# The projections of x moved from step 6 to step 7 of a quad in an attention and mixture-of-experts layer

**Profiler page.** One profiled execution on the slowest core, in us unless ns is written; L12 is line 12 of the kernel. 1 busy time (PEld: TensorE's weight loads), 2 busy tenths in 40 slices (PEclk: granted clock), 3 DMA queues, 4 the chain that ended last, 5 costly groups with the idle time before them and its releaser, 6 DMA issues.

```text
span 737.0 us, 16592 instructions
## 1 busy us (share of the span) xinstructions
PE 657.8 (89%) x4593; PEld 318.0 (43%) x4594; DVE 552.2 (75%) x1272; ACT 427.5 (58%) x973; POOL 268.9 (36%) x402
## 2 busy tenths in 40 slices
PE   1899999999999999999999999996979899978880
PEld 1242333343333433434333333332568676756660
DVE  4965776879979988987997997973666566765763
ACT  1055767767766766666766676675342354554552
POOL 3123213312343145243433234215053255554553
PEclk9999999999999999999999999998898999998985
DMA  4366675454243333333234324202320123443321
GB/s 79 71 148 134 128 149 121 90 119 98 48 85 85 76 75 77 65 87 87 50 64 106 73 47 82 63 3 58 100 59 22 48 81 106 115 121 104 114 88 71
DMA packets 161854, 62.65 MB, mean 85 GB/s; under 512 B 110586, under 2 KB 155516, under 8 KB 161808
## 3 DMA queue, kind: packets, MB, share of 16 engines
q1 hardware_dynamic: 152960, 46.46, 29.0%
q0 software_dynamic: 5648, 13.26, 5.9%
q10 hardware_dynamic: 3200, 2.36, 1.0%
HBM read 38.04 MB, written 24.26 MB: 85 GB/s over the span
## 4 chain that ended last, share of the span: by engine, by line
PE 72%; issue 6%; DVE 6%; ACT 5%; DMA 5%; POOL 2%; another core or an unknown queue 2%; SPq 1%; ACTq 0%; POOLq 0%; DVEq 0%
PE scoreB L986 16%; PE pvp L1006 16%; PE scoreA L972 14%; PE scoreB L1515 3%; ACT prob L883 3%; DVE mx L916 3%; PE shared L525 3%; PE scoreA L1492 2%; PE pvp L1502 2%; PE shared L514 2%; PE scoreB L1443 2%; PE scoreA L1494 2%; PE scoreA L1493 1%; DMA y_dram<-prob 1%
## 5 line engine op out<-in xcount | busy, mean ns | idle before, releaser
L916 DVE TENSOR_REDUCE mx<-scoreA 128x2 f32<-128x1024 f32 x256 | 306.1, 1220 | 73.7 <-PE scoreA L972 71.0
L883 ACT ACTIVATE prob<-scoreB 128x512 f32<-128x512 f32 x512 | 279.5, 600 | 127.1 <-PE scoreB L986 122.9
L972 PE MATMUL scoreA<-ks,qs 72*128 72x512 bf16 x512 | 206.1, 410 | 12.5 <-DMA ks<-parts_dram 10.0
L986 PE MATMUL scoreB<-qs,ks 74*128 74x512 bf16 x512 | 201.3, 396 | 14.7 <-ACT prob L883 11.0
L1006 PE MATMUL pvp<-prob,v 128*32 128x512 f32 x1024 | 140.5, 622 | 0.8 <-ACT pv_sb L875 0.8
L972 PEld LDWEIGHTS scoreA<-ks,qs 72*128 72x128 bf16 x512 | 51.1, 102 | 154.6 <-DVE mx L916 69.1
L986 PEld LDWEIGHTS scoreB<-qs,ks 74*128 74x128 bf16 x512 | 49.8, 99 | 108.7 <-ACT prob L883 82.6
L1164 POOL DMA_INDIRECT y_dram<-prob x72 | 70.6, 981 | 70.3 <-ACT prob L1393 40.9
L810 POOL CAST parts<-qk 128x256 bf16<-128x256 f32 x32 | 12.6, 395 | 224.6 <-ACT v_raw L563 205.3
L488 POOL DMA_INDIRECT slots_dram<-rows,slot_i x64 | 63.3, 990 | 33.4 <-issue 17.4
L1333 DVE TENSOR_TENSOR prob<-scoreA,prob 128x256 f32<-128x256 f32 x72 | 30.4, 423 | 23.7 <-ACT prob L1387 16.7
(11 more groups left out here) (172 smaller groups left out, 880.5 us busy)
## 6 DMA issues: line engine op xcount, KB each, us to landing
qs<-parts_dram SPq DMA_DIRECT2D x96, 96.0 KB
parts_dram<-parts SPq DMA_DIRECT2D x32, 192.0 KB
slots_dram<-blank POOLq DMA_DIRECT2D x9, 520.0 KB
prob<-slots_dram SPq DMA_DIRECT2D x72, 65.0 KB
ks<-parts_dram SPq DMA_DIRECT2D x64, 64.0 KB
prob<-y_dram SPq DMA_DIRECT2D x8, 512.0 KB
ks<-parts_dram SPq DMA_DIRECT2D x32, 96.0 KB
xin<-in_L_attn_x SPq DMA_DIRECT2D x32, 64.0 KB, 2.2
```

The lines of the kernel that those rows point to most:

```text
L883: act.activation(prob[:, i % 2, j, 2 * u + c, :], scoreB[:, c], ACT.Exp, scale=SCALE).then_inc(exp_done, 1)
L916: dve.tensor_reduce(mx[:, i % 2, at // 2, at % 2 * 2:at % 2 * 2 + 2], scoreA[:, at % 2], AX.X, ALU.max).then_inc(max_done, 1)
L972: ins = pe.matmul(scoreA[:, at % 2, c], qs[0:KR, st, j, qc * P:(qc + 1) * P], ks[0:KR, st, j, :], start=True, stop=True)
L986: pe.matmul(scoreB[:, c], ks[0:KM, i, j, kc * P:(kc + 1) * P], qs[0:KM, i, j, :], start=True, stop=True).then_inc(b_ready, 1)
```

**Old kernel.**

| what | before |
|---|---|
| median of 3 (range) | 737.04 us (735.92 to 741.64) |
| the profiled execution | 738.76 us, span 737.0 us |
| TensorE matmul busy | 657.8 us (89%) |
| VectorE busy | 552.2 us (75%) |
| ScalarE busy | 427.5 us (58%) |
| GpSimd busy | 268.9 us (36%) |
| chain that ended last | PE 72%, issue 6%, DVE 6%, ACT 5%, DMA 5% |
| 110 to 480 us of the span | PE busy 359.86, DVE 318.52, ACT 254.57, POOL 129.88 us of 370.00; TensorE's clock 1.00 |

**Task.**

```python
# x: (8, 512, 128) float32; 16 heads of 8; 8 experts of 256, top 2, and a shared one
qkv = x @ w_qkv + b_qkv
qkv = qkv.reshape(B, 16, S, 24)            # no transpose: a "head" is a block of 32 tokens
q, k, v = jnp.split(qkv, 3, axis=-1)
attn = softmax(jnp.einsum('bhqd,bhkd->bhqk', q, k) / sqrt(8))
vals = jnp.einsum('bhqk,bhkd->bhqd', attn, v)
vals = vals.transpose(0, 2, 1, 3).reshape(B, S, 128)
x = layernorm(x + vals @ w_out + b_out)
gates = sigmoid(xf @ Wg)                   # top 2, normalized to a sum of 1
shared = silu(xf @ Ws1) * (xf @ Ws3) @ Ws2
h = silu(einsum('td,edf->tef', xf, We1)) * einsum('td,edf->tef', xf, We3)
routed = einsum('tef,efd,te->td', h, We2, w)
out = layernorm(x + (shared + routed) / 3)
```

**Change tried.** The job `qkv` (the projections of q and k for the quad four ahead, and of v for the quad one ahead) is issued after the score matmuls of step 7 instead of step 6. It comes last in that step, behind the job `gate` (in the last quad of a batch) or `oT` (in the second), and directly ahead of the last quarter of the value product. On GpSimd the addition of v's bias now stands ahead of the splitting of q and k.

```diff
--- before.py
+++ after.py
@@ -88,10 +88,10 @@
             kinds.append("xT")
         if at == 7 and i == 3 and (inner or 1 <= b <= self.batches):
             kinds.append("gate")
-        if at == 6 and (inner or s + 4 < self.quads or 0 <= s + 1 < self.quads):
-            kinds.append("qkv")
         if at == 7 and i == 1 and (inner or 1 <= b <= self.batches):
             kinds.append("oT")
+        if at == 7 and (inner or s + 4 < self.quads or 0 <= s + 1 < self.quads):
+            kinds.append("qkv")
         return kinds
 
     def number(self, kind, b, i):
@@ -801,6 +801,15 @@
                 q = 4 * b + i
                 if finishing(b) and i == 2:
                     deviation(pool, b)
+                if isinstance(b, int) and q == -4:
+                    columns_of_blanks()
+                if has(b, i, 1):
+
+                    need(pool, job_read, jobs.number("qkv", b, i) + 1)
+                    need(pool, pv_done, q)
+                    pool.wait_ge(w_loaded, 16 * 7)
+                    pool.tensor_tensor(v[:, (i + 1) % 2, :, :, 0:HD], v_raw[:],
+                                       bv[:, None].broadcast_to([P, 4, NCH, HD]), ALU.add).then_inc(v_ready, 1)
                 if has(b, i, 4):
 
                     n = q + 4
@@ -815,15 +824,6 @@
                     need(pool, split_step, 3 * n + 3)
                     pool.tensor_tensor(parts[:, :, :, 2, :], qkr[:], parts[:, :, :, 1, :], ALU.subtract) \
                         .then_inc(split_done, 1)
-                if isinstance(b, int) and q == -4:
-                    columns_of_blanks()
-                if has(b, i, 1):
-
-                    need(pool, job_read, jobs.number("qkv", b, i) + 1)
-                    need(pool, pv_done, q)
-                    pool.wait_ge(w_loaded, 16 * 7)
-                    pool.tensor_tensor(v[:, (i + 1) % 2, :, :, 0:HD], v_raw[:],
-                                       bv[:, None].broadcast_to([P, 4, NCH, HD]), ALU.add).then_inc(v_ready, 1)
 
                 if routing(b) and i == 0:
                     copy_rows(pool, b - 2)
```

**Forecast.** TensorE was taken to bound the kernel, busy 359.86 of the 370 us between 110 and 480 us. 18.5 us added less 7.5 saved gave 11 net, 8 after VectorE's quarter: 745 us, 8 times in 10 between 735 and 755.

**After the run.** The kernel now needs 4.9% more time.

| what | before | after |
|---|---|---|
| median of 10 | 741.31 us (735.92 to 746.10) | 779.97 us (772.00 to 790.14) |
| ratio, 95% interval | 1 | 1.0489 (1.0441 to 1.0536) |
| profiled execution, span | 738.76, 737.0 us | 768.81, 767.0 us |

The kernel became 4.9% slower, some 36 us by the ratio. The forecast was 745 us, with 755 us as its upper end: the direction was right, the size was not. Some executions of the change that took up to 790 us are left out of the ratio.

A forecast was written before the change was run, and what follows sets the result against it.

The forecast's parts named there:

- the gate's read: In steps 7 with the gate's job, projections wait for ScalarE's read of the shared bank: half the vals cost, 3.5 us.
- The step that failed: Splits on GpSimd come about 2 us later; the stack's transfers were taken to have room for that.
- Waits for ScalarE's copy of the transposed vals: At step 7 projections wait for ScalarE to copy vals' transposes from the shared bank: about 0.85 us, 8 times, 7 us.
- Transposes starting 0.18 us sooner: In stages with vals' transposes or the gate, they no longer wait for ScalarE's projections read: 16 times 0.18, 3 us back.
- The lag of the exponentials: With nothing between steps 6 and 7, the second matmul follows after 0.47 instead of 0.22 us: 0.25 us, 32 times, 8 us.
- Side by side, v's matmuls and the value product: Next to the value product, v's matmuls lose a 0.09 us delay, perhaps as much on the way out: 4.5 us saved.
- VectorE, which was to absorb a quarter: VectorE paces some stages, so it should absorb a quarter of the 11 us net, leaving 8 us.

**Why the size was wrong.**

**The main cause.** The change makes GpSimd's splits of q and k late, and with them all that GpSimd and SyncE issue behind them: the store of the parts, which went from 1.70 to 3.55 us into a stage, the loads of the stacked operands ("the stack"), and the scatters of token rows. TensorE then waits, and behind such waits its clock falls to half. The lateness has two sources: the projections come a step later, and v's bias, which must wait for the end of the value product, now stands ahead of the splits. The kernel before with nothing but that new order on GpSimd, and TensorE's program untouched, issued the store at 3.51 us and became 4.2% slower (772.74 us, ratio 1.0419); the whole change is 4.9% slower. In the profiled execution of that variant, its slowest of four, attention took 440.2 us instead of 396.5 (from the end of the value product in stage 1 to that in stage 28). 24.5 us of the difference lie ahead of 224 us, where TensorE waited four times for the stack (9.9 us) and lost 17.1 us to the lower clock. The other 19.2 us lie behind it, where it never waited for the stack. There the scatters of a batch's first quad ended 8.2 instead of 6.4 us into the stage, ScalarE and VectorE paused at their end, TensorE waited 1.6 to 1.7 us for them in each of four batches, and 20.5 us were lost to the clock.

**The second cause** stands in TensorE's own stream. All small jobs share one bank, so with the gate's job or the transposes of vals ahead of them at step 7 the projections wait until ScalarE has read the bank, 0.38 us behind the gate and 0.74 us behind the transposes. Around the gate's read the clock fell in five batches. With the gate's job put at step 6 the change took 8 us less, with GpSimd's old order 10 us less, and with both and the transposes at step 6 it took 26 us less (750.91 us, 1.3% over the kernel before).

**How this turned into time.** Over the same stages the change took 30.8 us more than the kernel before (427.3 against 396.5). 18.8 us of it are TensorE at half its granted clock, an estimate that takes TensorE to set the pace all the time: 11.9 us around the gate's read, 3.4 us behind waits for the stack and 3.4 us behind the pause at the scatters' end. 7.1 us are four waits for the stack of 1.6 to 2.1 us. About 5 us are the waits for ScalarE's reads (6.7 us) less what the transposes and the gate's matmuls gained by starting sooner. So in this execution the larger part of the clock was lost at the gate, though the late splits alone, in the kernel before, cost nearly as much as the whole change; how the change's 36 us divide between the two causes is not shown. That the half clock follows from the waits is read from the order of events: each stretch begins within 2.5 us of one, the kernel before has the gate's matmuls at the same step with no wait behind them and keeps its clock, and it has no such stretch at all in this part. No run held the clock while keeping the waits.

**The step that failed** was the sentence that the splits come about 2 us later and that the stack's transfers have room for that. The 2 us were right (1.85). The room was never read. In the steady part it was there: in the trace before, the last load of the stack was issued by 314.6 us for a stage that began at 320.2, and behind 185 us the change never waited for the stack. But between 80 and 185 us, while the slots were cleared and the experts' weights loaded, the loads began up to 8.3 us into a stage already before the change. There TensorE waited up to 2.1 us after it. And the scatters, which stand behind the splits on GpSimd, were not looked at: TensorE's wait at the pause behind them went from a batch's fourth quad to its first and grew from at most 1.18 to up to 1.69 us.

**What was missing altogether** is the clock. The forecast took every wait at its own length: the gate's read at 3.5 us, where the waits measured 2.2 us and the lost clock around them 11.9. With the gate's job at step 6, so that the 0.38 us waits behind its eight-column matmuls vanished, the stages behind 214 us took 10.7 us less (275.8 against 286.5), 8.6 us of it less lost clock. The stages ahead of them took 6 us more, though the edit changes little there, so how often the clock falls also varies from one execution to the next.

**The terms of the sum.** Waits for ScalarE's copy of the transposed vals: forecast 0.85 us each, measured 0.74. For the gate's read: forecast half of that, measured 0.38. Transposes starting 0.18 us sooner: measured. The lag of the exponentials when nothing fills the stretch between steps 6 and 7: forecast 0.25 us, there in the trace. Side by side, v's matmuls and the value product save 0.11 us on the way between them and 0.09 us at the product's start, 0.20 us, where 0.14 had been taken. So a stage with no second job at step 7 and no other wait takes 14.44 us instead of 14.37: both effects nearly cancel. That agrees with the run in which only the projections' place was left of the change (750.91 us): its attention part took 412.3 us, and 395.2 against 396.5 us before once the 17.1 us at the lower clock are taken out, by the same estimate. VectorE, which was to absorb a quarter, absorbed nothing that can be seen: a batch's second quads went from 14.95 to 15.68 us, by the whole wait of 0.74 us.

**What adds up and what doesn't.** Undone one at a time in the change, the gate's place gave 8 us back, the order on GpSimd 10 us, the transposes' place 3 us (not clear of noise), all three 26 us. The order alone cost the kernel before 31 us. So the parts don't add. That several waits can bring the clock down once, and that one can do what three do, would explain it; no run tested this.

**What stays open.** Behind most groups of four scatters ScalarE and VectorE go on only 0.8 to 1.3 us after GpSimd's last one, whatever TensorE has ready. Before the change the pause stands behind both groups of a batch, and TensorE feels it in the fourth quad alone (it waits 1.07 to 1.18 us, clock unchanged). With late splits it feels it in the first in most runs (up to 2.0 us, mostly with a slower stretch behind). With only the projections' place left of the change, 13.7 of the 17.1 us at the lower clock lie behind it. With a batch's eight scatters issued in one group on top of that, it left the first quad, stood at that group's end and cost TensorE 2.5 to 3.5 us each time, at 769.60 us in all; so it belongs to the scatters. By what they hold the other engines back wasn't found.

**What to carry to other kernels.**

Before work is moved in a pipeline that keeps one engine 97% busy, follow what the moved work feeds, on every engine, to the place where it is needed, and read there how much room is left; here it was a store, eight loads and a group of scatters, and a delay of 1.85 us was more than they could take, for the loads not in the steady part but where other transfers ran beside them. When two statements of another engine change places, look at every semaphore that the one now in front waits for: it becomes a wait of the one behind. And price a wait of TensorE in a full stream with the stretch at half clock that may follow it; in this case those stretches cost some 19 us of 31 by the estimate above, and the waits the rest.

**What the hardware showed that was not expected.**

- Waits of 1.6 to 2.1 us, and of 0.38 us behind eight-column matmuls, in a stream that is otherwise full, were in most cases followed by 3.5 to 10 us at the lower clock, and once, with the order on GpSimd alone, by 17 us; waits of up to 1.18 us in the attention part of the kernel before never were. With that order alone the mean granted clock from 110 to 480 us was 0.91, against 1.00 before.
- After a group of four scatters (5 us of issue on GpSimd) ScalarE and VectorE stood still together, in most places until 0.8 to 1.3 us after the last; after eight in a row VectorE went on 1.7 to 1.9 us after the last, and TensorE waited 2.5 to 3.5 us.
- The changed program varied more than the one before: 772 to 790 us over ten executions, against 736 to 746.
